# A wait for landing after each pair of indirect transfers on GpSimd, in four layers of a graph network

## What was changed

After every second indirect transfer of a group GpSimd waits until all transfers of the group so far have landed. This holds for the scatter of layer 0 (`add0`) and for `gather`, which all three gathers use; `gather` takes the number of earlier uses of the slot for the count. No transfer, size or order is changed.

```diff
-            def gather(n, table, rows, word, h):
+            def gather(n, table, rows, word, h, use):
 
                 for k in range(K):
                     pool.indirect_dma_start(out=rows[:, h, k, :], out_offset=None, in_=table[:, :],
                                             in_offset=bass.IndirectOffsetOnAxis(ap=ring[:, h, word + k:word + k + 1], axis=0)
                                             ).then_inc(got[h], 16)
+                    if k % 2:
+                        ready((got[h], use * 16 * K + 16 * (k + 1)))
...
                     for k in range(K):
                         pool.indirect_dma_start(out=weights0[:, :], out_offset=bass.IndirectOffsetOnAxis(ap=words0[:, g, k:k + 1], axis=0),
                                                 in_=words0f[:, g, K + k:K + k + 1], in_offset=None).then_inc(added[u], 16)
+                        if k % 2:
+                            ready((added[u], w * 16 * K + 16 * (k + 1)))
...
-                gather("1a", tab1, g1, M_REL, s)
+                gather("1a", tab1, g1, M_REL, s, uses[0])
...
-                gather("2", tab2, g2, M_SRC, s)
+                gather("2", tab2, g2, M_SRC, s, uses[0] + past("2", s))
...
-                gather("3a", tab3, g3, M_SRC, s)
+                gather("3a", tab3, g3, M_SRC, s, uses[0] + past("3a", s))
```

## What the kernel has to compute

```python
h = jnp.maximum(_layernorm(x), 0.0)
x = x + L0(h)   # Wh = h @ W + b; sim = cosine(Wh[row], Wh[col]); segment_sum(base * relu(+-sim) * Wh[col], row)
h = jnp.maximum(_layernorm(x), 0.0)
x = x + L1(h)   # 8 relations: e = leaky_relu(s[src] + d[dst]); softmax by dst; segment_sum(alpha * (h @ W[r])[src], dst)
h = jnp.maximum(_layernorm(x), 0.0)
x = x + L2(h)   # e = sigmoid(relu([x[src], x[dst]] @ We1) @ We2); m = e * x[src]; segment_sum and segment_max by dst; MLP
h = jnp.maximum(_layernorm(x), 0.0)
x = x + L3(h)   # 4 heads: e = leaky_relu(xl[src] + xr[dst]); softmax by dst; segment_sum(alpha * xl[src], dst); BN, MLP, BN
```

## Where the time went without the edit

| what | value |
|---|---|
| time, median of 3 runs | 5118.06 us (5113.83 to 5125.74) |
| profiled execution, its time | 5140.16 us |
| profiled execution, its span | 5138.4 us |
| GpSimd (POOL) busy | 3477.5 us (68%) |
| VectorE (DVE) busy | 3829.8 us (75%) |
| TensorE (PE) busy | 2478.7 us (48%) |
| mean share of the 16 DMA engines used by the software queue q0 | 14.9% |
| layer 0's scatter, L773: first and last start | 38.8 and 1129.9 us |
| gathers of layers 1 to 3, L731: first and last start | 1281.4 and 4533.2 us |

### Its profile

How to read it: one execution, slowest core, us unless ns; L and a number is a source line. 1 busy time by engine, 2 the same in 40 slices (tenths; PEclk the granted TensorE clock), 3 DMA queues, 4 the chain that set the end, 5 groups by cost and what they waited for, 6 DMA issues and landing times.

```text
span 5138.4 us, 59031 instructions
## 1 busy us (share of the span) xinstructions
PE 2478.7 (48%) x9128; PEld 1181.5 (23%) x9128; DVE 3829.8 (75%) x10273; ACT 1147.1 (22%) x2521; POOL 3477.5 (68%) x3644
## 2 busy tenths in 40 slices
PE   0000426667992000014444444456777777739992
PEld 0000212213882000012111111122333333313332
DVE  3655699987999976536777777755787787889993
ACT  1222002221882045411222222220000000013331
POOL 4677577762777777777777777756777777725562
PEclk9999997777996555557777777778898998969996
DMA  9996015672322266525888888837999999938980
GB/s 364 409 396 223 9 60 210 224 206 93 96 54 53 53 190 201 176 66 198 276 286 287 285 277 288 287 127 248 304 310 305 310 309 308 305 118 311 331 317 22
DMA packets 474031, 1142.15 MB, mean 222 GB/s; under 512 B 131213, under 2 KB 251029, under 8 KB 431340
## 3 DMA queue, kind: packets, MB, share of 16 engines
q1 hardware_dynamic: 167594, 579.38, 31.8%
q10 hardware_dynamic: 174402, 344.99, 18.6%
q0 software_dynamic: 131968, 217.09, 14.9%
HBM read 661.79 MB, written 476.95 MB: 222 GB/s over the span
## 4 chain that ended last, share of the span: by engine, by line
POOL 24%; PE 19%; DVE 19%; DMA 17%; issue 17%; ACT 2%; DVEq 2%; ACTq 1%; POOLq 0%; SPq 0%
POOL arena L731 23%; DMA arena<-tab,ring 8%; DMA arena<-pairs 7%; PE psum L1384 5%; PE psum L1385 4%; PE psum L1466 4%; PE psum L1294 2%; PE psum L1282 2%; DVE arena L2416 1%; DVE psum L1830 1%; DVE psum L1824 1%; DVE arena L1839 1%; DVE arena L1765 1%; DVE arena L2115 1%; DVE arena L2207 1%
## 5 line engine op out<-in xcount | busy, mean ns | idle before, releaser
L731 POOL DMA_INDIRECT arena<-tab,ring x2352 | 2290.0, 974 | 717.7 <-issue 704.9
L1384 PE MATMUL psum<-arena,ident 128*128 128x512 f32 x1176 | 727.5, 705 | 832.2 <-DMA arena<-tab,ring 640.0
L1765 DVE SCALAR_TENSOR_TENSOR arena<-arena,ns 128x64 f32<-128x64 f32 (+2 forms) x2351 | 868.2, 369 | 220.2 <-ACT arena L1021 93.3
L773 POOL DMA_INDIRECT weights<-arena x784 | 760.5, 970 | 307.2 <-issue 275.9
L1385 PE MATMUL psum<-arena,ident 128*128 128x512 f32 x1176 | 683.0, 666 | 0.0
L1384 PEld LDWEIGHTS psum<-arena,ident 128*128 128x128 f32 x1176 | 249.5, 225 | 1214.2 <-issue 993.0
L843 POOL TENSOR_TENSOR arena<-arena,score 128x256 f32<-128x256 f32 x294 | 232.6, 816 | 243.2 <-issue 123.5
L2324 DVE SCALAR_TENSOR_TENSOR arena<-psum,rowb 128x1024 f32<-128x1024 f32 x196 | 239.1, 1220 | 201.5 <-PE psum L1385 200.7
L1466 PE MATMUL psum<-arena,ident 128*128 128x512 f32 x784 | 361.6, 607 | 54.0 <-DVE arena L2416 53.7
L1581 DVE SCALAR_TENSOR_TENSOR arena<-arena,psum 128x128 f32<-128x128 f32 x784 | 218.1, 343 | 202.1 <-ACT psum L890 201.8
L1385 PEld LDWEIGHTS psum<-arena,ident 128*128 128x128 f32 x1176 | 255.6, 217 | 346.9 <-issue 346.9
(11 more groups left out here) (417 smaller groups left out, 4202.4 us busy)
## 6 DMA issues: line engine op xcount, KB each, us to landing
put<-zero SPq DMA_DIRECT2D x98, 1040.0 KB
arena<-put SPq DMA_DIRECT2D x98, 1040.0 KB
arena<-pairs ACTq DMA_DIRECT2D x98, 1024.0 KB, 11.0
spill<-arena ACTq DMA_DIRECT2D x98, 1024.0 KB
arena<-spill SPq DMA_DIRECT2D x98, 1024.0 KB
state<-arena ACTq DMA_DIRECT2D x147, 512.0 KB
weights<-zero SPq DMA_DIRECT2D x32, 1600.0 KB, 24.4
arena<-weights SPq DMA_DIRECT2D x32, 1600.0 KB, 7.4
```

Source lines behind the costliest of these rows:

```text
L731: pool.indirect_dma_start(out=rows[:, h, k, :], out_offset=None, in_=table[:, :], in_offset=bass.IndirectOffsetOnAxis(ap=ring[:, h, word + ...
L773: pool.indirect_dma_start(out=weights0[:, :], out_offset=bass.IndirectOffsetOnAxis(ap=words0[:, g, k:k + 1], axis=0), in_=words0f[:, g, K ...
L1384: pe.matmul(place, lhsT=ident[:, :], rhs=rows_of[0][:, s, columns, 0:width], start=True, stop=False)
L1765: beats.add(dve.scalar_tensor_tensor(out=rows[:, s, k, :], in0=before, scalar=mark(ns, g, k), in1=rows[:, s, k, :], op0=ALU.mult, op1=ALU. ...
```

## Measured

The kernel now needs 81.2% more time.

The changed kernel took 9290.6 us (median; 9275.05 to 9298.56) where the kernel before took 5128.08 us in the same comparison (5113.83 to 5145.9): a ratio of 1.8116, 95% interval 1.8088 to 1.8144. The profiled execution has a span of 9282.0 us, 4143.6 us above the 5138.4 us of before.

What follows compares the result with a forecast made beforehand. The prediction took GpSimd's issuing of indirect transfers as the bound: 392 x (2.5 + 2.0 + 2.8 + 2.8) = 3960 us, less a little for slack, so 5118 + 3900, about 9000 us; forecast 8900 us, between 7700 and 10200.

Steps and rivals of the forecast that it cites:

- GpSimd sets the pace: In the gathers and layer 0's scatter, GpSimd issues a transfer every 1.27 us without waiting for data.
- The cost is landing time that no longer overlaps, plus the restart: At each of 1568 pairs in scatter and gathers, the change adds about landing L - 0.97 us, all on the path.
- The sizes: Added time per pair: 2.5 us in layer 0, 2.0 in gather 1, 2.8 in gathers 2 and 3; 392 pairs each.
- The restart: After each pair's landing in scatter and gathers, GpSimd needs some 0.3 us to go on.
- The landing: Time L from the second issue of a pair: 3.5 us in layer 0, 3.0 in gather 1, 3.8 in gathers 2 and 3.
- slack and rounding: A little taken off the 3960 us for spots where GpSimd had slack, and 5118 + 3900 rounded to about 9000 us.
- The way to the other side: Shorter queues let gathers and loads land early enough for PE to gain 1%, about 5060 us; chance of faster 0.02.

## Afterwards

### Why the prediction was right, and where its terms were off

**GpSimd sets the pace: right.** The prediction took GpSimd's issue of one transfer after another for the pace. Before the change an indirect transfer started on average every 1.26 to 1.30 us through the 784 of each gather stage, with next to no wait for data; the four stages fill 4094 of 5138 us. With the waits in the scatter alone the kernel took 6043 us, 908 more than before, and the scatter itself 932 us more: a delay of GpSimd goes nearly whole into the time. One reading was off. The prediction counts 1068 of the 1091 us of the scatter as issue without a gap, but 31 us of them lie ahead of the first scatter, and GpSimd had two pauses there (the last figure of each line is the longest):

```profile
POOL weights L773 <- issue: 275.9, 782, 38.0
POOL arena L725 <- DMA tab<-arena: 46.9, 1, 46.9
```

A total of "issue" hides a single long pause. That is slack which a delay could use.

**The cost is landing time that no longer overlaps, plus the restart: right, and this is the main cause of the measured outcome.** GpSimd stood idle 4262 us more before its indirect transfers than in the kernel before, and the span grew by 4144 us. What ended 4189 us of its idle time (3099.7 at the gathers, 1089.5 at the scatter) is the landing of its own transfers, where before it had ended none of it. In the quietest spot a pair cost 2.12 us of landing and 0.87 us of restart where 1.26 us had gone by before. The same four waits per group on transfers that had long landed left the time at 5131.7 us against 5135.3, so it isn't the wait instructions; half as many blocking waits gave 7270 us, 2.72 us for each against 2.64 us, so the loss comes with each wait that blocks and is about the same after two transfers as after four.

The Trainium skill, "Perfetto Trace Analysis", section "DMA Instruction — SWDGE (GPSIMD)", says that the profiled end of such an instruction is the end of descriptor generation and not of the data's way. The traces agree in this: the instruction shows 0.95 us and its data has landed 2.1 us or more from its start; that hidden part is what a wait exposes. The Trainium skill, "DMA: Bandwidth & Descriptors", section "Anatomy of one DMA — SWDGE (gpsimd) path", puts the fixed cost of a transfer at about 2.0 us, most of it the receipt of the write. The quiet landings of 2.1 us here agree with the size, and no run here shows what they consist of.

**The sizes: mixed, within the range (8900 us forecast, 9291 measured).** The forecast took 3.5 us of landing in layer 0, 3.0 in layer 1 and 3.8 in layers 2 and 3, and 0.3 us to go on, so 2.5, 2.0, 2.8 and 2.8 us per pair. Measured were 2.38, 2.22, 3.07 and 2.96 us. Two terms were mis-sized, and partly cancel:

- The restart. It was put at the 0.30 us seen between issues that don't wait. After a wait of the change it is 0.84 to 0.88 us on average in the four stages, 0.56 us more, and the trace has GpSimd waiting for a landing 1563 times (1173 + 390) at 1568 waits: about 880 us too little.
- The landing. It was put too long. What a pair pays is the landing of its second transfer; on average that took 3.1 us in the scatter, 2.6 us in layer 1, 3.5 us in layer 2 and 3.4 us in layer 3, where the forecast had 3.5, 3.0, 3.8 and 3.8: about 600 us too much. The medians are lower (2.1, 2.4, 2.6 and 2.8 us), because a part of the landings is long: in the scatter between 100 and 400 us, with the DMA engines full, they took 5.7 us.

The forecast worked from one median of 5.5 us for the scatter before. That was a mixture of stretches with the engines full (5.8 us) and lightly loaded (2.1 us).

The terms summed to 3960 us; with the measured sizes they give 3960 + 880 - 600 = 4240 us. Measured were 4168 us in the stages. What is left is about the slack: of the scatter's pauses of 38.0 and 46.9 us the changed kernel shows no more than 8.0 and 2.1 us, so they took up some 75 us of the delay. The forecast of 8900 us had allowed 180 us for slack and rounding (3960 - 3782), which was too much. That it came within 5% of 9291 us is in part luck: two errors of 600 and 880 us had opposite signs.

**The way to the other side: refused by the trace.** The rival was that shorter queues would make rows land early enough to gain 1%, because TensorE waits for them. Its wait for gathered rows rose from 640 to 2908 us, since the rows were asked for later: GpSimd was on the path, as the prediction said. The rival's cause, a backlog of the gathers' own, isn't borne out either, and the prediction shared it when it put the landing of 7.83 us in layer 2 partly down to many transfers ahead in the queue. The scatter landed in 2.1 us without any waits once the DMA engines were lightly loaded, and the gathers of layer 2 took 7.1 us with only two outstanding when large stores filled the engines. How much the gathers' own queue added in layer 2 before the change no run separates.

**Off the path.** The mean granted clock of TensorE fell from 0.805 to 0.680 of its full 2.4 GHz, with the engine idle longer, and its matrix multiplications took 875 ns instead of 705 on the costliest line. The four stages, whose pace GpSimd sets, account for the difference within 25 us, and from the last gather to the end the kernel took 607 us where it had taken 605: that cost next to nothing here.

### What to carry to other kernels

Here an engine issued asynchronous transfers back to back and "issue" was nearly all its idle time. Its rate was then set by the issue period, and every wait put into that stream cost the landing less what could be done meanwhile, plus a restart. The cost can be worked out beforehand: number of blocking waits x (landing from the last start + restart - issue period), less the pauses that the engine had anyway. For the quiet pair it gives 2.12 + 0.87 - 1.26 = 1.73 us. A wait on something that has long been done cost nothing, so place waits as far behind the transfers as the buffers allow. Take the landing from the window of the stage, as a mean and not as a median: 2.1 us at the median and 3.1 us on average were both true of the scatter. And when "issue" is a large total, look at its longest piece before you call the engine gapless.

### What the runs showed of the hardware that was not expected

- A blocked wait of GpSimd ahead of an indirect transfer costs 0.84 to 0.88 us on average from the landing to the next start (0.74 to 0.83 us of it a single "issue" gap in the rows shown); the gap is 0.30 us when the wait is already met. Waits already met, some 1500 of them, changed the time by a factor of 0.9993 (0.9972 to 1.0013).
- The landing went with the load of the DMA engines and hardly with the number of transfers outstanding. The scatter took 5.8 us without waits and 5.7 us with two outstanding at DMA shares of 1.02 and 1.01, and 2.1 us both ways at 0.23 and 0.07. In layer 1 the stretches shown have 2.50 us with two outstanding and 2.59 us with four.
- In layer 2, taking away 1040 KB of stores beside each group (DMA share 0.40 to 0.29) shortened a pair from 5.66 to 5.21 us. That is about half of what a pair there takes longer than in layer 1; the other half is open. The same stores put end to end lengthened a pair to 8.72 us.
